# Edge attention, last part: weighted values in two one-pass parts for the product with the source matrix

**Trace summary.** One profiled execution on the slowest core, in us unless ns is written; L12 is line 12 of the kernel. 1 busy time (PEld: TensorE's weight loads), 2 busy tenths in 40 slices (PEclk: granted clock), 3 DMA queues, 4 the chain that ended last, 5 costly groups with the idle time before them and its releaser, 6 DMA issues. The chain is left out here.

```text
span 1394.5 us, 22320 instructions
## 1 busy us (share of the span) xinstructions
PE 1209.6 (87%) x6848; PEld 930.9 (67%) x6848; DVE 872.8 (63%) x2322; ACT 678.6 (49%) x1494; POOL 335.5 (24%) x380
## 2 busy tenths in 40 slices
PE   3999999999688898899799788097968999999996
PEld 2689898979576797689589588086534555555552
DVE  7813434343345777877767767744547778888886
ACT  2212020202024553554555455134559998998994
POOL 5324242421211311411401201421530011111112
PEclk9999999999969999999999889599879999999998
DMA  7000000000110000000000000200000000000001
GB/s 194 1 31 24 8 23 8 23 8 0 36 53 1 1 1 1 0 0 0 0 0 0 0 1 1 86 1 0 0 0 1 1 16 9 15 15 8 16 16 31
DMA packets 25511, 21.93 MB, mean 16 GB/s; under 512 B 2406, under 2 KB 20332, under 8 KB 25324
## 3 DMA queue, kind: packets, MB, share of 16 engines
q1 hardware_dynamic: 25452, 21.20, 5.2%
HBM read 17.00 MB, written 4.19 MB: 15 GB/s over the span
## 5 line engine op out<-in xcount | busy, mean ns | idle before, releaser
L1725 DVE CUSTOM_DVE_ANT_0 t_prob<-t_banks,t_mask 128x512 f32<-128x512 f32 x256 | 165.9, 686 | 61.9 <-PE t_banks L1790 61.9
L1798 PEld LDWEIGHTS t_banks<-ident,t_prob 128*128 128x128 f32 x1024 | 111.6, 141 | 122.7 <-issue 48.4
L1686 ACT ACTIVATE t_prob<-t_prob,t_low 128x512 f32<-128x512 f32 x256 | 185.9, 729 | 0.5 <-DVE t_low L1725 0.5
L932 ACT ACTIVATE d_gates<-d_banks,d_gate_bias 128x264 f32<-128x264 f32 (+2 forms) x312 | 161.4, 571 | 49.5 <-PE d_banks L100 39.1
L1798 PE MATMUL t_banks<-ident,t_prob 128*128 128x128 f32 x1024 | 151.0, 280 | 6.1 <-DVE t_prob_turned L1734 4.1
L1694 ACT COPY t_prob_turned<-t_banks 128x512 f32<-128x512 f32 x192 | 111.6, 582 | 10.7 <-PE t_banks L1798 10.4
L519 ACT CAST base_split<-ps_base 128x512 fp32r<-128x512 f32 x32 | 18.8, 587 | 154.6 <-PE ps_base L100 154.6
L938 ACT ACTIVATE d_gates<-d_state 128x512 f32<-128x512 f32 (+2 forms) x88 | 45.7, 519 | 72.8 <-DVE d_state L1037 42.9
L98 PE MATMUL d_banks<-d_h_dozens,d_wih_split 128*128 128x264 f32 (+1 forms) x208 | 66.0, 317 | 15.9 <-DVE d_h_dozens L1009 9.9
L1790 PE MATMUL t_banks<-t_qk 32*128 32x512 f32 x512 | 73.9, 647 | 2.7 <-DVE t_low L1725 2.7
L149 DVE TENSOR_SCALAR x_all<-ln_sum,ln_mean_var,ln_rstd 128x128 f32 (+1 forms) x192 | 55.3, 352 | 32.5 <-POOL ln_rstd L141 32.1
(11 more groups left out here) (341 smaller groups left out, 3202.0 us busy)
## 6 DMA issues: line engine op xcount, KB each, us to landing
x_all<-in_x SPq DMA_DIRECT2D x16, 256.0 KB, 5.6
xt<-in_xT SPq DMA_DIRECT2D x16, 256.0 KB, 2.6
out<-x_all SPq DMA_DIRECT2D x16, 256.0 KB, 2.3
s_adjt<-in_adjT SPq DMA_DIRECT2D x1, 1024.0 KB, 6.0
s_adj<-in_adj SPq DMA_DIRECT2D x1, 1024.0 KB, 8.3
d_at<-in_adjT SPq DMA_DIRECT2D x1, 1024.0 KB, 5.5
d_wih<-in_WihT SPq DMA_DIRECT2D x1, 1024.0 KB, 5.1
e_adj<-in_adj SPq DMA_DIRECT2D x1, 1024.0 KB, 5.9
```

The source lines that it names most:

```text
L932: act.activation(gates[:, k % 2, GATE[gate], 0:columns(k)], ps[:, n % RING, 0:columns(k)], ACT.Tanh, bias=gate_b[:, p - 1, GATE[gate]:GATE ...
L1686: act.activation(prob[:, r % RING, h], prob[:, r % RING, h], ACT.Exp, bias=low[:, r % RING, h:h + 1], scale=-1.0, accum_out=sums[:, r // C ...
L1725: dve.tensor_tensor_reduce(prob[:, r % RING, h], ps[:, S + h], mask[:, r % C], 1.0, -BIG, ALU.add, ALU.min, low[:, r % RING, h:h + 1]).the ...
L1798: last = pe.transpose(ps[:, T + h % 2, k * P:(k + 1) * P], prob[:, r % RING, h, k * P:(k + 1) * P], ident[:])
```

**Old kernel.**

| what | us |
|---|---|
| median of 3 runs | 1396.18 (1393.91 to 1397.17) |
| the profiled execution | 1396.35 |
| its span in the trace | 1394.5 |
| PE / DVE / ACT / POOL busy over the span | 1209.6 / 872.8 / 678.6 / 335.5 |
| in the stretch 984.00 to 1023.70 (39.70): PE / DVE / ACT / POOL busy | 39.46 / 29.22 / 29.95 / 24.65 |
| granted TensorE clock in 979 to 984, and in 984.00 to 1023.70 | 0.50, 0.99 |

**Computes.**

```python
def _L2_gnn_ref(H, W_lin, W_val, a, W_out, A0, src, dst):
    ...
    attn = ex / denom[src]
    Vt = Xv[:, dst].transpose(1, 0, 2, 3)
    Y = jax.ops.segment_sum(attn[..., None] * Vt, src, num_segments=n)
    Y = Y.transpose(1, 0, 2, 3).reshape(bt, n, d)
    return Y @ W_out.T
...
x = _layernorm(x + _L2_gnn_ref(x, L2_gnn_W_lin, L2_gnn_W_val, L2_gnn_a, L2_gnn_W_out, adj, L2_gnn_src, L2_gnn_dst), axis=-1)
```

**Patch.** ScalarE writes `av` rounded to float32r (the type that is multiplied in one pass) as a high part, VectorE writes the rest as a low part, also float32r. TensorE multiplies both parts with `scatter` as float32r: four one-pass products per batch where there were two float32 products. The lags of VectorE's and ScalarE's steps and the waits are set anew. The copy to `y` and the product with `W_out` keep their float32 type.

```diff
+            av_s = tb("y_av_split", [P, 2, 2, EC, D], F32R)
...
                 def weighted(g, n):
-                    wait_apart(pool, y_ready, g, n - GB)
+                    wait_apart(pool, av_lo, g, n - GB)
...
             @block.scalar
             def _(act):
-                credit(act, y_copied, norm.normed)
+                credit(act, av_hi, y_copied, norm.normed)
+
+                def av_high(g, n):
+                    wait(act, av_done, g, n)
+                    wait(act, y_ready, g, n - 2)
+                    act.copy(av_s[:, n % 2, 0], av[:, n % GB]).then_inc(av_hi.sem, 1)
...
-                staggered(act, ((1, y_copy), (4, apply)))
+                staggered(act, ((1, av_high), (2, y_copy), (4, apply)))
 
             @block.vector
             def _(dve):
-                credit(dve, shifted, norm.summed, norm.counted, norm.averaged)
+                credit(dve, av_lo, shifted, norm.summed, norm.counted, norm.averaged)
+
+                def av_low(g, n):
+                    wait(dve, av_hi, g, n)
+                    dve.tensor_tensor(av_s[:, n % 2, 1], av[:, n % GB], f(av_s[:, n % 2, 0]),
+                                      ALU.subtract).then_inc(av_lo.sem, 1)
...
-                staggered(dve, ((4, shifts), (2, statistics)))
+                staggered(dve, ((1, av_low), (4, shifts), (3, statistics)))
 
             @block.tensor
             def _(pe):
                 credit(pe, y_ready, o_ready)
 
                 def to_sources(g, n):
-                    wait(pe, av_done, g, n)
+                    wait(pe, av_lo, g, n)
                     wait(pe, y_copied, g, n - 2)
                     for c in range(EC):
-                        last = pe.matmul(ps[:, n % 2], av[:, n % GB, c], f(scatter[:, c]), start=c == 0, stop=c == EC - 1)
+                        for h in range(2):
+                            last = pe.matmul(ps[:, n % 2], av_s[:, n % 2, h, c], scatter[:, c],
+                                             start=c + h == 0, stop=(c, h) == (EC - 1, 1))
                     last.then_inc(y_ready.sem, 1)
```

More of the change, by code:

```diff
@@ L1467, in edge_attention @@
             ps = tmp.enter_context(nc.psum_tensor("y_banks", [P, 4, N], F32))
-            av_done, y_ready, y_copied, o_ready, shifted = (
-                count("y_" + n) for n in ("av_done", "y_ready", "y_copied", "o_ready", "shifted"))
+            av_done, av_hi, av_lo, y_ready, y_copied, o_ready, shifted = (
+                count("y_" + n) for n in ("av_done", "av_hi", "av_lo", "y_ready", "y_copied", "o_ready", "shifted"))
             block = tmp.enter_context(nc.Block())
```

**Predicted.** The prediction took a ring of statistics, power and shift, 3.83 us per batch, as the bound: fifteen periods of 57.5 us against 38.6 (+18.9), less 1.4 at the start, net +17.5, giving 1413.5 us, range 1409 to 1418.

**After the run.** New time over old: 1.0206, so slower.

The changed kernel takes 1421.48 us (median of 4, 1419.99 to 1424.12) against 1395.05 us before (median of 4, 1390.08 to 1397.17): the ratio estimated from the runs is 1.0206, 95% interval 1.0167 to 1.0246 (the two medians alone give 1.0189). It is slower by 26.4 us; whether that is more or less than 2% the runs leave open.

The account below looks back on a forecast made before the run.

Parts of the forecast that it names:

- this ring: Changed block: VectorE's statistics, GpSimd's power and VectorE's shift pass once per batch, 3.83 us each; fifteen periods cost +18.9 us.
- TensorE's gain: TensorE in the changed block: four one-pass matmuls take about 1 us, about 0.8 us less per batch.
- The added passes: ScalarE and VectorE in the changed block: one more pass over 256 elements each, an estimated 0.4 us.
- the strongest rival of the prediction: Changed block: ring hidden, ScalarE bounds with 2.36 + 0.4 us, about 1397.4 us or 1395; within 0.2% was given 0.04.
- the fill of the pipeline: Start of the block: shorter cold products against two more passes bring the first sum forward by an estimated 1.4 us.
- The tail behind the last sum: End of the block, after the last sum: claimed to be unchanged.
- the size of a lap: Changed block: 3.83 us per batch, taken from the last batch, low part fitting into idle time; fifteen take 57.5 us.
- The clock: TensorE, busy less than half of the block, may clock lower; at half clock its work, about 3.7 us, still fits.

**Why the prediction was right in direction and too small.**

The prediction was 1413.5 us, 1409 to 1418; the change ended at 1421.48, slower by 26.4 us where 17.5 was said. A lap below is the time from the start of one batch's sum on VectorE to the start of the next one's; a batch's statistics are its sum, mean and variance; the block has sixteen batches, so fifteen laps.

**The main cause.** The change moved VectorE's statistics from lag 2 to lag 3, next to the shift of the same batch at lag 4. GpSimd's two steps for the inverse root lie between those two. Before, a whole other batch's statistics filled that time. Now VectorE waits it out in every batch: statistics, power, shift, and only then the next batch's sum. With that lag alone, in the kernel before and with all products left in float32, the time went from 1395.41 to 1419.14 us. With the power replaced by an addition (1.04 to 0.22 us), which leaves the inverse root out, the changed block shrank by 14.0 us. With the split into high and low part kept, the statistics put ahead of the shifts and the high part made one slot earlier, it took 62.81 us instead of 78.45. The prediction named this ring, and the runs bear it out.

**TensorE's gain was real and worth almost nothing.** Four one-pass products take 1.20 us in the rows instead of 1.88 (0.68 us less, where about 0.8 was said), but TensorE's matmuls were idle 24.7 us of the new block waiting for the low part. The added passes took 0.39 us on ScalarE and 0.42 on VectorE, as estimated, and ScalarE, which the strongest rival of the prediction had as the bound, was busy only 26.63 of 49.00 us. Only the fill of the pipeline profited: from the first weighted values to the first sum it took 6.92 us instead of 8.26, a gain of 1.34 us where 1.4 was said. The tail behind the last sum stayed (5.63 and 5.64 us), as said.

**The step that failed: the size of a lap.** The prediction took 3.83 us from the last batch of the block, where GpSimd has no weighted values and VectorE no low part left to make, and used it for fifteen laps. It let the low part fit into VectorE's idle time and put at nothing what the work of the two engines, run side by side, costs either of them. Measured over fifteen laps it is 65.16 us and not 57.5. The last two laps of the changed kernel, in its drained end, are indeed 3.87 and 3.89 us; the steady ones are 4.45. Two collisions between VectorE and GpSimd make the difference:

- The shift (0.16 us alone) lasts 0.57 us when it starts just behind GpSimd's weighted values, and ends with them. With the weighted values made to wait for the shift, all sixteen shifts took 161 to 165 ns and the block was 3.9 us shorter (its fifteen laps 4.3 us).
- The addition of epsilon on GpSimd (0.23 us alone) lasts 0.39 us when VectorE's low part started just ahead of it. In the run with the lag alone, which has no low part, it is 0.23 us, and the steady lap 4.28 us instead of 4.45.

Twelve times 0.41 us is 4.9, twelve times 0.16 is 1.9, and 0.06 us in each of fifteen laps, 3.89 over 3.83, is 0.9: 7.7 us, which is the whole gap between 57.5 and 65.16.

The Trainium skill states the rule behind both, on the page SBUF — State Buffer, section "SBUF: two separate sides": VectorE and GpSimd share a pair of ports as an exclusive lock, which a VectorE instruction with two SBUF inputs takes against a GpSimd instruction that reads SBUF; whichever starts first keeps it for its whole length. The traces agree in both directions: 0.57 us where GpSimd was first, 0.39 where VectorE was first. The `ln_stats` instructions have one input. In the kernel before, weighted values run beside them, and in the changed kernel nothing of GpSimd's does; they take 0.87 us a batch in both. Two lines of the timeline before:

```profile
1005.12 0.87 DVE L124 BATCH_NORM_STATS2 ln_stats<-ln_sum 128x6 f32<-128x128 f32 x4
...
1005.62 0.62 POOL L1481 TENSOR_TENSOR y_av<-e_v_all,e_e_all 128x256 f32 x1
```

The remaining distance, from 25.2 us of block to 26.4 us of medians, lies outside the block and within what runs of one kernel differ by (1390.08 to 1397.17).

**The clock.** The prediction let TensorE's clock fall without cost, but held its work to be less than half of the block. It was busy 30.06 of 49.00 us, and the granted clock did fall. Stretches of the kernel after (length, busy us and count of PE, PEld, DVE, ACT, POOL, granted clock, DMA share, GB/s):

```profile
977.80:983.20 5.40, 5.38 (x17) 4.59 (x18) 1.05 (x3) 1.86 (x5) 1.19 (x2) 0.53 0.00 0
987.50:1036.50 49.00, 30.06 (x135) 24.90 (x134) 31.31 (x122) 26.63 (x66) 22.26 (x34) 0.79 0.00 0
...
987.49:991.95 4.46, 2.16 (x15) 1.79 (x14) 2.85 (x13) 2.42 (x6) 2.03 (x4) 1.00 0.01 4
...
1014.25:1018.70 4.45, 2.88 (x10) 2.29 (x9) 2.85 (x13) 2.42 (x6) 2.02 (x4) 0.50 0.00 0
```

It is no cause. The last two lines are one lap each: with a granted clock of 1.00 it takes 4.46 us, with 0.50 it takes 4.45. And in the run with the lag alone the granted clock was 1.00 from 984 to 1040 us and the laps were 4.28 us all the same.

**What to carry to other kernels.**

Before a lag in a software pipeline is changed, list for each pair of steps on one in-order engine what lies between them on other engines: a step whose input comes from its neighbour by way of a second engine closes a ring, and where the ring is longer than any engine's own work, its length is the time per batch, whatever the bounding engine gained. Price a ring from a stretch in which the other engines do their full work; rows of the drained end leave out the collisions. If one engine's load is to be cut, find out first what a lap costs once the added steps have pushed the old ones apart or together.

**What the runs showed of the hardware.**

A blocked instruction shows as busy. VectorE's shift on 128x4 elements is in the profile with 0.57 us of work instead of 0.16, and GpSimd's addition with 0.39 instead of 0.23. The hold is not in the idle time: VectorE's idle time ahead of the shift is 1.34 us where the shift took 0.57, and 1.34 us where it took 0.16. The sign is a small instruction that ends with the other engine's instruction or just behind it. The unloaded duration of the same form, elsewhere in the same trace, gives the size of the hold. And a collision can be moved off the ring at no cost in work: the wait that put the weighted values behind the shift gave the block 3.9 us back.
